# Expert units taken by couples on TensorE, with three buffers of gated results

**Profile.** One profiled execution on the slowest core, in us unless ns is written; L12 is line 12 of the kernel. 1 busy time (PEld: TensorE's weight loads), 2 busy tenths in 40 slices (PEclk: granted clock), 3 DMA queues, 4 the chain that ended last, 5 costly groups with the idle time before them and its releaser, 6 DMA issues.

```text
span 1245.6 us, 46567 instructions
## 1 busy us (share of the span) xinstructions
PE 1105.8 (89%) x20216; PEld 572.4 (46%) x20216; DVE 834.0 (67%) x1229; ACT 759.2 (61%) x1456; POOL 313.0 (25%) x306
## 2 busy tenths in 40 slices
PE   2899998999989999899999999999997339999998
PEld 1455555555555554555545545555544233323232
DVE  4567776677767676667866677666776565666564
ACT  3677778777777667767677667686765103333332
POOL 8222232323223233232332322323222400000000
PEclk8999999999999999999999999999999659999999
DMA  4100111101111011110011100111000500000000
GB/s 84 31 15 12 22 30 31 33 14 28 23 31 33 13 23 27 32 32 14 19 31 30 33 11 23 31 30 33 13 3 14 86 1 1 1 9 9 1 9 9
DMA packets 66354, 28.75 MB, mean 23 GB/s; under 512 B 53416, under 2 KB 61928, under 8 KB 66152
## 3 DMA queue, kind: packets, MB, share of 16 engines
q1 hardware_dynamic: 66152, 25.78, 9.7%
HBM read 9.96 MB, written 1.05 MB: 9 GB/s over the span
## 4 chain that ended last, share of the span: by engine, by line
PE 70%; DVE 11%; issue 9%; ACT 7%; POOL 2%; DMA 0%; ACTq 0%; DVEq 0%; SPq 0%; POOLq 0%
PE ring L691 14%; PE ybank L776 9%; PE ring L907 6%; DVE em L1304 5%; PE ybank L922 5%; PE ring L913 4%; PE oss L788 4%; PE ring L715 4%; PE ring L701 4%; PE ring L756 4%; PE oss L791 3%; PE ring L643 2%; PE ring L733 2%; PE xtb L745 2%; ACT rstd L987 1%
## 5 line engine op out<-in xcount | busy, mean ns | idle before, releaser
L1304 DVE TENSOR_TENSOR em<-em,gs 128x1536 f32<-128x1536 f32 (+1 forms) x192 | 296.7, 1566 | 8.5 <-ACT em L1020 8.2
L1020 ACT ACTIVATE em<-ring 128x512 f32<-128x512 f32 x480 | 248.6, 599 | 8.1 <-ACT dtf L997 3.8
L776 PE MATMUL ybank<-em,xdt 64*32 64x64 f32 (+1 forms) x12288 | 187.8, 239 | 26.6 <-issue 20.3
L576 POOL TENSOR_TENSOR ysq<-yg 128x512 f32<-128x512 f32 x96 | 130.5, 1360 | 278.1 <-DVE yg L1324 278.1
L776 PEld LDWEIGHTS ybank<-em,xdt 64*32 64x32 f32 x12288 | 154.3, 106 | 84.4 <-issue 57.5
L1166 ACT ACTIVATE em<-ring 128x512 f32<-128x512 f32 x128 | 69.5, 595 | 136.6 <-PE ring L907 136.6
L756 PE MATMUL ring<-rt,lt 128*64 128x512 bf16 x960 | 146.2, 394 | 6.1 <-ACT em L1020 4.0
L1332 DVE TENSOR_TENSOR on<-oss,rr 128x256 f32<-128x256 f32 x96 | 40.6, 423 | 150.4 <-ACT rr L1030 150.2
L1486 DVE TENSOR_TENSOR em<-em,ring 128x512 f32<-128x512 f32 x128 | 82.3, 684 | 82.5 <-PE ring L913 77.6
L1028 ACT ACTIVATE rr<-oss,eps 128x256 f32<-128x256 f32 x96 | 45.5, 474 | 111.7 <-PE oss L791 110.7
L1311 DVE SCALAR_TENSOR_TENSOR yt<-xs,col,ybank 128x256 f32<-128x256 f32 x192 | 83.2, 474 | 37.4 <-PE ybank L776 37.3
(11 more groups left out here) (174 smaller groups left out, 1526.3 us busy)
## 6 DMA issues: line engine op xcount, KB each, us to landing
x_b<-x_t SPq DMA_DIRECT2D x48, 128.0 KB
cm<-bc SPq DMA_DIRECT2D x24, 224.0 KB, 2.7
rt<-lt SPq DMA_DIRECT2D x120, 24.0 KB
cw<-in_L_conv_t_cw SPq DMA_DIRECT2D x6, 320.0 KB, 3.2
cw<-in_L_conv_b_cw SPq DMA_DIRECT2D x6, 320.0 KB, 3.3
x_in<-in_x SPq DMA_DIRECT2D x4, 256.0 KB, 3.8
xs<-in_L_ffn_w SPq DMA_DIRECT2D x2, 512.0 KB, 7.2
zs<-in_L_ffn_w SPq DMA_DIRECT2D x2, 512.0 KB, 9.3
```

The costliest lines, as they stand in the source:

```text
L576: pool.tensor_tensor(out=ysq[c % 2][:], in0=yg[c % 2][:], in1=yg[c % 2][:], op=ALU.mult).then_inc(s_ysq, 1)
L776: mm = pe.matmul(ybank[QUAD * q:QUAD * (q + 1), ab, to:to + hi - lo], xdt[m % 2][rows, 8 * (i % 2) + 4 * first + q, r, :], em[rows, p % EM ...
L1020: emptied(act.activation(em[:, p % EM_SLOTS, :, HALF * j:HALF * (j + 1)], o.rearrange("p (h t) -> p h t", h=HEADS), ACT.Exp), "seg", n, i, ...
L1304: dve.tensor_tensor(e, e, gs[n % 2][:, i:i + 1, 0:wide].to_broadcast([P, HEADS, wide]), ALU.mult).then_inc(s_w, 1)
```

**Old kernel.**

| what | value |
|---|---|
| time, median of 3 runs | 1249.68 us (1249.12 to 1252.4) |
| profiled execution: its time / its span | 1247.55 us / 1245.6 us |
| mean granted TensorE clock | 0.958 |
| TensorE matmuls, busy | 1105.8 us (89%) |
| VectorE / ScalarE / GpSimd, busy | 834.0 / 759.2 / 313.0 us |
| L907, first projections | 256 matmuls, 73.2 us |
| L913, second projections | 256 matmuls, 66.5 us |
| L922, third projections | 256 matmuls, 69.0 us |

**Reference program.**

```python
logits = jnp.einsum('bsd,de->bse', x, gate_w) + gate_b
probs = jax.nn.softmax(logits, axis=-1)
top_probs, top_idx = jax.lax.top_k(probs, 2)
top_probs = top_probs / jnp.sum(top_probs, axis=-1, keepdims=True)
dispatch = jnp.sum(jax.nn.one_hot(top_idx, n_experts, dtype=x.dtype) * top_probs[..., None], axis=-2)
h1 = jnp.einsum('bsd,edh->bseh', x, w1)
h2 = jnp.einsum('bsd,edh->bseh', x, w2)
hidden = jax.nn.silu(h1) * h2
expert_out = jnp.einsum('bseh,eho->bseo', hidden, w3)
return jnp.einsum('bseo,bse->bso', expert_out, dispatch)
```

**Modification.** TensorE takes units by couples: projections of k, the spreads of k + 2 and k + 3, projections of k + 1, third projections of k - 1 and of k. The gated results have three buffers in place of two, and VectorE's wait for a free one follows. The order on ScalarE and VectorE is as it was. `xm` moves to make room.

```diff
--- before.py
+++ after.py
@@ -244,9 +244,9 @@
         w3s = sb("w3s", [P, E, C])
         emf = em[:].rearrange("p a b c -> p (a b c)")
         sil = [[emf[:, CK * (2 * k + b):CK * (2 * k + b + 1)] for b in range(2)] for k in range(2)]
-        hidden = [[emf[:, CK * (4 + 2 * k + b):CK * (5 + 2 * k + b)] for b in range(2)] for k in range(2)]
+        hidden = [[emf[:, CK * (4 + 2 * k + b):CK * (5 + 2 * k + b)] for b in range(2)] for k in range(3)]
         moe = rstd[:, 0, :]
-        xm = [emf[:, CK * k:CK * (k + 1)] for k in (8, 9)]
+        xm = [emf[:, CK * k:CK * (k + 1)] for k in (10, 11)]
         gate_w = sb("gate_w", [P, 2, E])
         gate_b = sb("gate_b", [P, E])
         rank = sb("rank", [P, E])
@@ -919,7 +919,7 @@
                 if e == 0 and q:
                     pe.wait_ge(s_oc2, q)
                 for b in range(2):
-                    mm = pe.matmul(bank[6][C * b:C * (b + 1), :], w3s[:, e, :], hidden[k % 2][b],
+                    mm = pe.matmul(bank[6][C * b:C * (b + 1), :], w3s[:, e, :], hidden[k % 3][b],
                                    start=(e == 0), stop=(e == E - 1), skip_group_check=True)
                 mm.then_inc(s_eo, 1)
 
@@ -933,14 +933,20 @@
 
             spread_mix(0)
             spread_mix(1)
-            for k in range(NCK * E):
+            experts_in(0)
+            spread_mix(2)
+            for k in range(1, NCK * E - 1, 2):
                 experts_in(k)
-                if k:
-                    expert_out(k - 1)
-                if k + 2 < NCK * E:
-                    spread_mix(k + 2)
+                for later in (k + 2, k + 3):
+                    if later < NCK * E:
+                        spread_mix(later)
+                experts_in(k + 1)
+                expert_out(k - 1)
+                expert_out(k)
                 if k % E == 1 and k > E:
                     sum_to_tokens(k // E - 1)
+            experts_in(NCK * E - 1)
+            expert_out(NCK * E - 2)
             expert_out(NCK * E - 1)
             sum_to_tokens(NCK - 1)
 
@@ -1481,9 +1487,9 @@
                 for b in range(2):
                     dve.wait_ge(s_sil, 2 * k + b + 1)
                     dve.wait_ge(s_h2, 2 * k + b + 1)
-                    if k >= 2:
-                        dve.wait_ge(s_eo, k - 1)
-                    dve.tensor_tensor(hidden[k % 2][b], sil[k % 2][b], bank[2 * b + 1][:], ALU.mult).then_inc(s_hid, 1)
+                    if k >= 3:
+                        dve.wait_ge(s_eo, k - 2)
+                    dve.tensor_tensor(hidden[k % 3][b], sil[k % 2][b], bank[2 * b + 1][:], ALU.mult).then_inc(s_hid, 1)
                 if k % E == 2 and k > E:
                     add_sum(k // E - 1)
             add_sum(NCK - 1)
```

**Outcome.** Run time stayed within half a per cent, down by 0.37%.

The changed kernel takes 1246.09 us where the kernel before takes 1252.09 us (medians of 22 runs each); the ratio is 0.9963, 95% interval 0.9945 to 0.9981. The medians alone lie 6.0 us apart. The profiled execution took 1241.59 us, its span is 1239.6 us.

A forecast was written before the change was run, and what follows sets the result against it. The prediction took TensorE, busy for all 60 of 60 us, to bound the kernel where the change acts. Saving 0.11 + 0.15 = 0.26 us per couple, 31 times, gives 8.1 us: 1241.6 us forecast, range 1237.5 to 1247.5.

The forecast's parts named there:

- the costs of the shapes: On TensorE, per couple: entering the spread's shape costs about 0.11 us, entering the third projections' about 0.15; one entry each saved.
- the third buffer: Gated results on VectorE: a third buffer takes the third projections' lateness off VectorE; no size given.
- VectorE's product fits with 0.23 us to spare: Between second projections: two spreads and first projections give 1.60 us, VectorE needs 1.37 to empty both banks.
- its way to the slower side: Second projections' weight loads wait for VectorE's second product: 0.4 us stall per couple, 1254 us; slower by over 0.3%: 0.06.
- the sum: TensorE's saving over the experts: 0.11 + 0.15 = 0.26 us of 6.50 per couple, 31 times, 8.1 us.

**Why the prediction was right about the tile shapes and wrong about the wait.**

**The main cause of the outcome.** TensorE set the time throughout the experts' part. It pays for each change of tile shape, and the new order has two fewer per couple of units. That takes 0.25 us off 6.50, of which a new wait for VectorE gives 0.095 back: a couple takes 6.34 us, 31 times, and the kernel 1246.09 us in place of 1252.09 (ratio 0.9963, interval 0.9945 to 0.9981). The chain of waits after holds nothing but TensorE from one couple to the next, as before.

**Right: the costs of the shapes.** The prediction put 0.11 us on entering the spread's shape and 0.15 on entering that of the third projections, from the lengths of the groups before. After, a second spread takes 0.22 instead of 0.32 and two units' third projections 1.87 instead of 2.02. With the spreads alone coupled a couple took 6.39 us, the 0.11 by itself. The Trainium skill, TensorEngine Tiling (Array Packing), section "Key Properties", says that a change of tiling mode, not a mere change of tile, drains TensorE. The trace agrees: the first weight load in a new shape goes out only 0.07 or 0.08 us before the old shape's last matmul ends, whereas inside a shape loads go out 0.43 us ahead of their matmuls.

**Right: the third buffer isn't the gain.** The prediction said only that it spares VectorE a wait. With two buffers and the new order VectorE's product started 1.16 us after the second projections had ended, and a couple still took 6.33 us.

**Wrong: that VectorE's product fits with 0.23 us to spare.** In the new order two spreads and one unit's first projections stand between two units' second projections. The prediction took this gap as 1.60 us from the lengths in the chain, and VectorE's need as 0.09 + 1.28 = 1.37 us to empty both banks. The need was right: in the changed kernel's trace the second projections ahead of the gap ended at 1104.12, the product at 1105.49. The gap was 0.32 us too long, in three parts. The chain of waits starts a group where the last matmul ahead of it ends (1105.71 for the second projections behind the gap), but the group's first matmuls start at 1105.55, 0.16 earlier. The waiting weight load goes out 0.06 after the product's end. And such a matmul, when it starts together with its load, takes 0.10 longer (0.69 in place of 0.59). So 0.23 to spare becomes 0.09 too little, and the group took 0.95 us in place of 0.86. With half of that product's columns left out, the load went out 0.27 us ahead of its matmul, the group took 0.86 again and a couple 6.24 us. With one spread in place of two in the gap the group took 1.12 us, another wait of 0.05 for silu showed up, a couple took 6.66 us and the kernel became slower than before (ratio 1.0043, interval 1.0016 to 1.007). The prediction had named this late load as its way to the slower side, priced at 0.4 us per couple, nearly the whole 0.43 us by which a load leads its matmul; most of that lead is spare, and the price was 0.095. It belonged in the sum: with 29 couples at 0.095 and the last, which has one spread in the gap, at 0.31, it cost 3.1 us of the 8.1 forecast in the trace.

**Missed: the ends of the chunks.** The transposes of a finished sum used to follow a spread; they now follow third projections, and take 0.59 us in place of 0.44, three times: 0.45 us given back. The sum left this out. It also counted a saved spread in each of 31 couples, where the last has only one spread (0.1 us).

**The size.** 8.1 us were forecast, 4.6 (2.4 to 6.9) were measured; 8.1 - 3.1 - 0.45 - 0.1 = 4.45 accounts for it. The absolute forecast of 1241.6 us was low by 4.5 us. The terms left out are 3.65 us, and the median of the kernel before, over more runs, stood 2.4 us above the one that the sum began with; together 6.05, and the difference of 1.6 lies within what the runs vary (1240.41 to 1253.77 us for the changed kernel).

**What to carry to other kernels.**

Group TensorE's work by tile shape, and price each entry from rows of the trace: the length of a group that follows another shape less that of one that doesn't. When grouping takes work out from between a bank's writer and its next writer, count the gap to the start of the next writer's first matmul in the timeline, not to its piece in the chain (0.16 us later here), and leave 0.16 us more for the released load to go out and to get ahead of its matmul. The same grouping won 0.16 us per couple with two spreads in the gap and lost 0.16 with one. An engine that is busy for 60 of 60 us can still be stalling: look for the same group with two lengths.

**What the runs showed of the hardware that wasn't expected.**

A late weight load costs less than its lateness. In the changed kernel one batch's load went out 0.43 us behind its twin (1105.55 against 1105.12), together with its matmul, and the group lost 0.095 us. With half of the product left out it went out 0.15 us behind and the group lost nothing. Where between the two the cost begins wasn't measured.

Starting together with its load costs a matmul of the projections from 64 rows 0.10 us (0.69 against 0.59), whether the late product or a new shape is the reason: the first matmuls behind the spreads ("1104.59 0.70 PE L907 MATMUL ring<-xs 64*128 64x512 f32 x2") show the same length.

Weights load while matmuls of the same rows run. The loads for the second projections of both batches run from 1102.66 to 1102.86, while the first projections, in the same two halves of 64 rows, run on to 1103.26. The Trainium skill, TensorE: Matmul & The Clock Gate, section "The mechanism", states under "What overlaps and what doesn't" that loads overlap matmuls in flight only where the row group differs, though the same section also lets a load for the background weight buffer go ahead. The trace shows an overlap within one row group, as long as the shape stays, so it agrees with the second sentence and not with the first.

What varies between executions lies ahead of the experts. The instructions up to the first L907 (the first projections of the first unit) are the same in all six kernels, yet L907 begins between 1022.2 and 1039.0 us, 16.8 us apart, while a couple repeats to 0.01 us within a trace, but for the ends of chunks and the first and last couple. The kernel with the spreads alone coupled, whose experts' part was 3.5 us shorter than before, had the longest span, 1251.6 us. For changes of this size the trace of the stage tells more than the whole kernel's time. What makes the first part vary was not followed up.
